# A transformer layer's second attention with one product for q, k and v, its loop written out, and layer norm and router placed inside its steps

## The chip, the cores and the metric

The kernel runs on one NeuronCore of a Trainium2 chip. The metric is device time in microseconds of one execution. The engines named below are PE (TensorE, the matrix products and the transposes), DVE (VectorE), ACT (ScalarE), POOL (GpSimd) and SP (SyncE, here only a queue of DMAs). Each engine works through its own instructions in the order of the program, and they meet at semaphores.

## What is computed

The reference embeds image patches and text tokens of 32 samples (36 + 32 = 68 tokens each, 2176 in all, 256 features), then applies an attention, a quantised feed-forward layer, a second attention and a mixture of experts, each on layer-normed input and added to the stream. The change touches the second attention and what lies between it and the experts:

```python
def _L1_attn_ref(ids, qkv_w, qkv_b, proj_w, proj_b):
    N_HEAD = 16
    qkv = ids @ qkv_w.T + qkv_b
    q, k, v = jnp.split(qkv, 3, axis=-1)
    wei = jnp.einsum('btd,bsd->bts', q, k)
    wei = jnp.where(tril, wei, jnp.float32(0.0))
    out_h = jnp.einsum('bts,bsd->btd', wei, v)
    out = jnp.tile(out_h, (1, 1, N_HEAD))
    return out @ proj_w.T + proj_b
...
h = h + _L1_attn_ref(_layernorm(h, axis=-1), ...)
h = h + _L1_ffn_ref(_layernorm(h, axis=-1), ...)
```

There is one head of 16 features and no softmax: the scores are masked and used as they are. The experts (`_L1_ffn_ref`) take the layer-normed stream, choose one of 8 experts per token by the largest of 8 logits (`Wr`, `br`), and apply two products of that expert.

## The kernel before

All is float32 in this part. The stream lies in SBUF as `hT`, features on partitions (2 blocks of 128), tokens along the free dimension. Work on tokens goes in 17 tiles of 128, taken in 8 pairs and one single tile (`LN_STEPS` = 9 steps of at most 256 tokens). The attention goes in 8 groups of 4 samples (272 tokens, `GROUPS`, `GN`). PSUM is used by hand as 8 banks.

Around the change the program runs through these parts:

- The second layer norm's end: `to_features(2)` (L1629 and after) transposes normalised pairs on PE, ACT writes them to `yT`. DVE then reduces the projection weight over its 16 repeats (`pj`, L1433), for which PE waits.
- The second attention. Per group, `y_group` (L1404) copies the group's tokens on DVE; PE makes q (`q_of7`, L1876, 16 output columns), k and v (`kv_of7`, L1883 and L1889; v per sample with the tokens as the stationary operand, so that v comes out with tokens on partitions), the scores (`weights7`, L1898), the weighted sum (`attend7`, L1907) and the projection (`project7`, L1915). ACT moves q, k and the sum from PSUM (L945, L949, L953), DVE masks the scores (L1414), adds the bias of v (L1409) and adds the projection to `hT` (L1421). On PE a step holds the scores of the group before, q of this one, the sum of the one before, k and v of this one, the projection of the one before. Groups 2 to 7 run in a hardware loop (`Fori`) of two groups on PE, DVE and ACT, with addresses worked out in registers.
- The third layer norm, behind the last group: `to_tokens(3)` (L1627) transposes all pairs to tokens on partitions, ACT writes them to `tm` (L770), DVE takes statistics (L1080, L1090 to L1097) in two halves of tiles (`HALVES`), POOL makes the reciprocal deviation by a power (L595, L597), DVE normalises each pair into one of two buffers (L1117).
- The router, pair by pair: PE transposes the normalised pair (`z_transposed`, L1950), ACT writes it to `zTs` (L786) and copies the normalised rows to `hT` (L789, semaphore `z_kept`), PE multiplies by `Wr` (L1958). SP stores each pair's normalised rows and stream rows to DRAM (L539, L540) when `z_kept` tells so. DVE adds the bias to all logits (L1453) and works out the routing.
- The experts: POOL gathers rows (L706), SP loads the expert's first weights, PE multiplies (L2003, L2014).

Each order is written out by hand, once per engine; the waits are semaphore counts. These lines show the step of PE:

```python
if not first:
    weights7(g - 1, 1 - par)
if not last:
    q_of7(g, par)
if not first:
    attend7(g - 1, 1 - par)
if not last:
    kv_of7(g, par)
if not first:
    project7(g - 1, 1 - par)
```

Of the kernel before, what the change touches and what calls it, by code (L numbers as in the profile page):

```python
# [49 lines left out]
         HALVES)  # L50
# [18 lines left out]
HS = 16  # L69
NREP = 16  # L70
# [33 lines left out]
def program(nc, a, out):  # L104

    ctx = ExitStack()
    with ctx:
# [35 lines left out]
        def last_experts():  # L143
# [121 lines left out]
        wqkv = sb("wqkv", [P, C * 3 * HS])  # L265
        wqkv_v = wqkv[:, :].rearrange("p (c n) -> p c n", c=C)
        bq1 = sb("bq1", [HS, 1])
        bk1 = sb("bk1", [HS, 1])
        bv1 = sb("bv1", [S, HS])
# [4 lines left out]
        r = Region(tm_t, 0, TILES * D)  # L274
        y7 = [r.take([C, GN]) for _ in range(2)]
        q7 = [r.take([GN], parts=HS) for _ in range(2)]
        k7 = [r.take([GN], parts=HS) for _ in range(2)]
        v7 = [r.take([GB, HS], parts=S) for _ in range(2)]
        w7 = [r.take([GB, S], parts=S) for _ in range(2)]
# [7 lines left out]
        z3 = hT_t[:, :].rearrange("p (t d) -> p t d", t=TILES)  # L287
# [6 lines left out]
        rev = r.take([E])  # L294
        thr = r.take([E, TILES])
# [6 lines left out]
        it24 = r.take([MAX_TILES, E])  # L302
        te = r.take([MAX_TILES])
        triu = r.take([P], BF16)
        onesb = r.take([P], BF16)
        r = Region(moe_w, HEAD_SLOT * WE, HEAD_SLOT * WE + C * FF)
        col_start = r.take([MAX_TILES])
        slot_row = r.take([P])
        tile_no = r.take([TILES])
# [49 lines left out]
        (a1_y, a1_qps, a1_kps, a1_q, a1_k, a1_vps, a1_v, a1_wps, a1_w, a1_ops, a1_o, a1_pps, a1_res) = [  # L359
            sem(n) for n in (  # L360
                "a1_y a1_qps a1_kps a1_q a1_k a1_vps a1_v a1_wps a1_w a1_ops a1_o a1_pps a1_res").split()]
        (z_kept, rt_c, rt_lgps, rt_lg, rt_step, rt_cntps, rt_pos, rt_te, rt_pps, rt_cb, z_out,
# [3 lines left out]
                "z_kept rt_c rt_lgps rt_lg rt_step rt_cntps rt_pos rt_te rt_pps rt_cb z_out "  # L366
# [15 lines left out]
        def zTps(par):  # L382
            return ps[:, 2 + par, :]

# [90 lines left out]
        def _(sp):  # L475
# [15 lines left out]
            for t, n in ((wqkv, "wqkv"), (bq1, "bq1"), (bk1, "bk1"), (bv1, "bv1"), (pjb, "pjb")):  # L491
                sp.dma_start(t[:, :], a[n]).then_inc(ld_a1, 16)
# [42 lines left out]
            for u in range(LN_STEPS):  # L535
                sp.wait_ge(z_kept, u + 1)
                lo, hi = 2 * u, 2 * u + pairs(u)
                rows = zs[lo * P:hi * P, :].rearrange("(t p) d -> p t d", p=P)
                sp.dma_start(rows[:, :, 0:D], z3[:, lo:hi]).then_inc(z_out, 16)  # L539
                sp.dma_start(rows[:, :, D:2 * D], tm[:, lo:hi]).then_inc(z_out, 16)  # L540
# [13 lines left out]
        def _(gp):  # L554
# [127 lines left out]
            ln_rstd_all(3)  # L682

# [17 lines left out]
                             pattern=[[1, P]], channel_multiplier=-1).then_inc(rt_c, 1)  # L701

# [26 lines left out]
        def _(act):  # L729
# [36 lines left out]
            def evac_tok(k):  # L766
                def step(u, par, n):
                    g = through(k, u)
                    act.wait_ge(ln_tokps, g + 1)
                    act.activation(tm_t[:, u * 2 * D:(u * 2 + n) * D], tokps(par)[:, 0:n * D],  # L770
                                   ACT.Copy).then_inc(ln_tok, 1)
                for u in range(LN_STEPS):
                    step(u, u % 2, pairs(u))

            def evac_zT(k):
                def step(u, par, n):
                    g = k * LN_STEPS + u
                    act.wait_ge(ln_zT, g + 1)
                    w = n * P
                    if k == 2:  # L780
                        src = zTps(par)[:, 0:C * w].rearrange("p (c n) -> p c n", c=C)
                        ins = act.activation(yT[:, :, u * 2 * P:u * 2 * P + w], src, ACT.Copy)
                    else:
                        wait(act, rt_lgps, u - 1)
                        src = zTps(par)[:, 0:C * w].rearrange("p (c n) -> p c n", c=C)
                        ins = act.activation(zTs[par][:, :, 0:w], src, ACT.Copy)  # L786
                    ins.then_inc(ln_out, 1)
                    if k == 3:
                        act.activation(hT_t[:, u * 2 * D:(u * 2 + n) * D], z[par][:, 0:n * D],  # L789
                                       ACT.Copy).then_inc(z_kept, 1)  # L790
                for u in range(LN_STEPS):
                    step(u, u % 2, pairs(u))
# [146 lines left out]
            evac_zT(2)  # L939


            def evac_q7(g, par):
                act.wait_ge(a1_qps, g + 1)
                wait(act, a1_wps, g - 1)
                act.activation(q7[par], ps[0:HS, 0, 0:GN], ACT.Identity, bias=bq1[:, 0:1]).then_inc(a1_q, 1)  # L945

            def evac_k7(g, par):
                act.wait_ge(a1_kps, g + 1)
                act.activation(k7[par], ps[0:HS, 1, 0:GN], ACT.Identity, bias=bk1[:, 0:1]).then_inc(a1_k, 1)  # L949

            def evac_o7(g, par):
                act.wait_ge(a1_ops, g + 1)
                act.activation(o7[par], ps[0:HS, 4, 0:GN], ACT.Copy).then_inc(a1_o, 1)  # L953

            act.wait_ge(ld_a1, 80)
            evac_q7(0, 0)
            evac_k7(0, 0)
            evac_q7(1, 1)
# [35 lines left out]
        def _(dve):  # L994
# [105 lines left out]
            def gather_stats(k):  # L1100

                for u in range(HALF):
                    stats(k, u, u % 2, 2)
# [1015 lines left out]
```

## Time and profile before

| what | before |
|---|---|
| median of 3 runs | 716.71 us (715.58 to 717.42) |
| the profiled execution's own time | 720.79 us |
| its span, first to last instruction | 719.0 us |
| mean granted clock of PE | 0.908 of full speed |
| busy share of the span: PE, DVE, ACT, POOL | 85%, 55%, 35%, 21% |

The page cuts the span into 40 slices; the attention and the router lie in slices 24 to 29. A share of the span says little here, since each part of the program has another limit: a stretch has to be read by itself, with a table of busy time by stretch, and then in order of time, where a row that begins behind an idle time names what ended it in brackets.

### The profile page before, as it was taken

The numbers are of one execution on the slowest core, as the hardware profiler recorded it, in microseconds if no ns is written. First come the engines' busy times: TensorE is split into PE (matmuls) and PEld (weight loads), VectorE is DVE, ScalarE is ACT, GpSimd is POOL, SyncE is SP. The second block draws the span as 40 slices with busy tenths as digits, with TensorE's granted clock in tenths as the row PEclk, the third lists the DMA queues.
The fourth block names the chain that finished last, engine by engine and source line by source line (L and its number), as shares of the span: only waits on it lengthen the run. The fifth ranks groups of instructions, "written<-read, shape, count | busy, mean of one in ns | idle before, by whom it ended". The sixth has DMA issues, their size and how long they took to land. (4 is left out here: it accounts for less than half of the span.)

```text
span 719.0 us, 11551 instructions
## 1 busy us (share of the span) xinstructions
PE 610.3 (85%) x3969; PEld 490.4 (68%) x3969; DVE 397.2 (55%) x950; ACT 251.2 (35%) x565; POOL 150.7 (21%) x198
## 2 busy tenths in 40 slices
PE   3985789988898798888887579997649999999995
PEld 2662567666676686777775446566639999999994
DVE  4466575777877849888776762235433323232221
ACT  0144445544554456545442232224202212121120
POOL 2011133433322312111111300003031323232211
PEclk9999799999999979999999868776559999999999
DMA  9702133223322200000000035003375555656410
GB/s 335 258 4 44 32 58 59 54 54 55 57 56 48 41 1 0 2 1 1 0 1 0 1 119 233 0 0 118 132 263 198 186 214 183 211 175 224 168 64 0
DMA packets 52150, 65.65 MB, mean 91 GB/s; under 512 B 39689, under 2 KB 44588, under 8 KB 47601
## 3 DMA queue, kind: packets, MB, share of 16 engines
q1 hardware_dynamic: 48664, 55.91, 25.2%
q0 software_dynamic: 3072, 8.53, 3.8%
q8 instruction: 32, 0.52, 0.3%
q10 hardware_dynamic: 360, 0.52, 0.2%
q14 instruction: 22, 0.17, 0.1%
HBM read 53.46 MB, written 12.41 MB: 92 GB/s over the span
## 5 line engine op out<-in xcount | busy, mean ns | idle before, releaser
L2003 PEld LDWEIGHTS ps<-yT,moe_w 128*128 128x128 f32 x768 | 91.7, 196 | 2.8 <-issue 1.7
L2003 PE MATMUL ps<-yT,moe_w 128*128 128x128 f32 x768 | 92.2, 279 | 1.1 <-ACT yT L975 1.1
L2014 PE MATMUL ps<-moe_w,yT 128*128 x384 | 86.7, 379 | 0.0
L2014 PEld LDWEIGHTS ps<-moe_w,yT 128*128 128x128 f32 x384 | 71.2, 190 | 8.7
L1790 PE MATMUL ps<-tm,moe_w 128*128 128x272 f32 x288 | 76.3, 413 | 0.8 <-DVE tm L1278 0.8
L1790 PEld LDWEIGHTS ps<-tm,moe_w 128*128 128x128 f32 x288 | 56.4, 201 | 13.3 <-DVE tm L1278 1.2
L975 ACT ACTIVATE yT<-ps 128x256 f32<-128x256 f32 x24 | 9.2, 384 | 153.6 <-PE ps L1992 153.6
L1519 DVE TENSOR_SCALAR yT<-ps,yT 128x128 f32<-128x128 f32 x96 | 27.0, 344 | 60.2 <-PE ps L2003 60.2
L636 POOL TENSOR_TENSOR moe_w<-moe_w 68x544 f32<-68x544 f32 x32 | 36.8, 1149 | 105.0 <-DVE moe_w L1181 105.0
L706 POOL DMA_INDIRECT hT<-normed_rows,inv x24 | 23.5, 981 | 133.5 <-DVE yT L1531 99.1
L1528 DVE TENSOR_TENSOR yT<-ps,wi 128x256 f32<-128x256 f32 x24 | 10.2, 424 | 63.4 <-PE ps L2014 63.4
L1197 DVE TENSOR_SCALAR tm<-ps,bk,hmask 128x272 f32<-128x272 f32 x64 | 31.4, 552 | 17.1 <-PE ps L1709 17.1
L1688 PE MATMUL ps<-moe_w 68*68 68x33 f32 x512 | 37.3, 229 | 2.2 <-ACT moe_w L802 2.1
L1559 PE MATMUL ps<-moe_w,wi 128*128 128x288 f32 x96 | 28.1, 456 | 12.0 <-DMA bproj<-in_b_proj 12.0
L888 ACT ACTIVATE moe_w<-ps,convb 128x272 f32<-128x272 f32 x48 | 23.1, 486 | 41.9 <-PE ps L1790 41.9
L1688 PEld LDWEIGHTS ps<-moe_w 68*68 68x68 f32 x512 | 35.5, 146 | 3.1 <-ACT moe_w L813 2.9
L1680 PE MATMUL ps<-moe_w 128*68 128x276 f32 x128 | 36.2, 405 | 1.3 <-ACT moe_w L829 1.0
L1648 PE MATMUL ps<-tm,moe_w 128*68 128x272 f32 x128 | 35.9, 404 | 0.9 <-ACT yT L750 0.9
L1559 PEld LDWEIGHTS ps<-moe_w,wi 128*128 128x128 f32 x96 | 20.4, 216 | 18.8 <-DMA bproj<-in_b_proj 12.0
L712 POOL DMA_INDIRECT out_rows<-yT,dest x24 | 24.3, 1011 | 37.7 <-DVE yT L1531 32.2
L813 ACT ACTIVATE moe_w<-ps 68x544 f32<-68x544 f32 x32 | 19.8, 620 | 34.1 <-PE ps L1671 34.1
L1822 PE MATMUL ps<-moe_w,wi 128*128 128x272 bf16 x128 | 17.6, 281 | 16.4 <-DVE moe_w L1335 13.4
(235 smaller groups left out, 1134.9 us busy)
## 6 DMA issues: line engine op xcount, KB each, us to landing
moe_w<-in_moe_w SPq DMA_DIRECT2D x32, 1024.0 KB, 5.3
shift<-moe_w SPq DMA_DIRECT2D x32, 146.6 KB
moe_w<-shift SPq DMA_DIRECT2D x32, 144.5 KB
moe_w<-in_patches SPq DMA_DIRECT2D x4, 864.0 KB, 12.6
moe_w<-in_w SPq DMA_DIRECT2D x2, 1024.0 KB, 17.4
normed_rows<-hT SPq DMA_DIRECT2D x8, 256.0 KB, 2.3
normed_rows<-tm SPq DMA_DIRECT2D x8, 256.0 KB, 2.7
wi<-in_b SPq DMA_DIRECT2D x1, 1024.0 KB, 15.7
```

The source lines that it names most:

```text
L636: gp.tensor_tensor(sx[b % 2], sx[b % 2], mx[b % 2].unsqueeze(2).to_broadcast([S, H, S]), ALU.subtract).then_inc(at_sub, 1)
L706: gp.indirect_dma_start(xt[i % X_BUFS], None, zs, bass.IndirectOffsetOnAxis(ap=inv[:, i:i + 1], axis=0)).then_inc(mo_xin[i % X_BUFS], 16)
L712: gp.indirect_dma_start(out, bass.IndirectOffsetOnAxis(ap=dest[:, i:i + 1], axis=0), ysb[i % 2], None, bounds_check=NTOK - 1, oob_is_err=F ...
L1197: ins = dve.tensor_scalar(kbd[g % 2][:, c].rearrange("p b (h n) -> p b h n", h=HC)[:, :, h], ps[:, 0, 0:GN].rearrange("p (b n) -> p b n", ...
L1519: ins = dve.tensor_scalar(hid[i % 2][:, j], ps[:, 2 * (i % 2) + 1, (j - FJ // 2) * P:(j - FJ // 2 + 1) * P], b1s[i % 2][:, j:j + 1], 0.0, ...
L1559: ins = pe.matmul(emb_ps(m), wproj[:, k, c * P:(c + 1) * P], patches[:, g, k], start=(k == 0), stop=(k == KP - 1))
L1648: ins = pe.matmul(ps[0:S, 4 + c, 0:HC * S], qu[g % 3][:, c, b % GB * S:(b % GB + 1) * S], kbd[g % 2][:, c, b % GB], start=True, stop=True)
L1680: ins = pe.matmul(ps[0:S, 2 + c, 0:HC * SP1], qv[g % 2][:, c, b % GB * S:(b % GB + 1) * S], pbd[:, c], start=True, stop=True)
L1688: ins = pe.matmul(ps[0:S, 1, h * (DH + 1):(h + 1) * (DH + 1)], prT[:, h], vaug[b % 2][:, h], start=True, stop=True)
L1790: ins = pe.matmul(ps[:, CONV_BANKS[n % 2], 0:GN], diag[:, PE_CHUNKS.index(j), k], uu[j // 2][:, j % 2, :, k:k + S], start=(k == 0), stop=( ...
L2003: ins = pe.matmul(ps[:, 2 * (i % 2) + j // 4, j % 4 * P:(j % 4 + 1) * P], w1[i % W1_BUFS][:, c * FF + j * P:c * FF + (j + 1) * P], xT[i % ...
L2014: ins = pe.matmul(ps[:, 4 + i % 2, 0:D], hid[i % 2][:, j], moe_w[:, bass.ds(e * WE + C * FF + j * D, D)], start=(j == 0), stop=(j == FJ - 1))
```

## The change

q, k and v of a group come from one product with 80 output columns: the weight is laid out with q at column 0, k at 32 and v at 64, padded with zeros, and one evacuation on ACT adds all biases (`s7`). DVE copies k down to partition 0, since the scores need q and k on the same partitions; v is transposed per sample on PE. The product reads `yT` directly, without a copy. The hardware loops are written out. The third layer norm's tile parts become pairs (the last holds three tiles), and its work is put into the attention's steps: at step s, the tokens and statistics of pair s - 2, the normalised transposes of pair s - 3, the router of pair s - 4. The normalised rows go to buffers of their own (`zb`), one per pair, and are stored from there, so the copy on ACT and `z_kept` go. Small buffers move, and POOL makes its index tables ahead of the third layer norm's powers. The logits move in PSUM bank 4 behind the columns that the weighted sum uses.

```diff
-         HALVES)
+         (*((t, t + 2) for t in range(0, TILES - 3, 2)), (TILES - 3, TILES)))
...
+K_AT, V_AT, QKV = 32, 64, 80
...
+        def tokens_ps(u):
+            return ps[:, 7 if u < PAIRS else 3, :]
+        def normed_ps(u):
+            return ps[:, {PAIRS - 1: 5, PAIRS: 6}.get(u, 1), :]
...
-                sp.wait_ge(z_kept, u + 1)
+                sp.wait_ge(ln_z, 2 * LN_STEPS + u + 1)
```

On POOL `ln_rstd_all(3)` moves behind the index tables. ACT's new order:

```diff
+            for s in range(GROUPS + 1):
+                if s > 1:
+                    evac_tok7(s - 2)
+                if s > 0:
+                    evac_o7(s - 1)
+                if s < GROUPS:
+                    evac_s7(s)
+                if s > 2:
+                    evac_z7(s - 3)
+            evac_tok7(PAIRS - 1)
+            evac_tok7(PAIRS)
+            for u in range(PAIRS - 2, LN_STEPS):
+                evac_z7(u)
```

DVE's copy of k and its new order:

```diff
+            def keys7(g):
+                dve.wait_ge(a1_s, g + 1)
+                dve.tensor_copy(k7[g % 2], s7[g % 2][K_AT:K_AT + HS]).then_inc(a1_k, 1)
...
+            for s in range(GROUPS + 1):
+                if s > 0:
+                    mask7(s - 1)
+                    values7(s - 1)
+                if s > 1:
+                    stats(3, s - 2, 0, 2)
+                if s < GROUPS:
+                    keys7(s)
+                if s > 1:
+                    moments(3, s - 2)
+                if s > 0:
+                    add7(s - 1)
+                if s > 1:
+                    normalise7(s - 2)
+            stats(3, PAIRS - 1, 0, 2)
+            stats(3, PAIRS, 0, 1)
+            moments(3, PAIRS - 1)
+            normalise7(PAIRS - 1)
+            normalise7(PAIRS)
```

PE's new product, the transposes of v, the start of the token transposes, and the new order:

```diff
+            def qkv7(g):
+                pe.wait_ge(ln_out, 2 * LN_STEPS + min(g + 2, LN_STEPS))
+                wait(pe, a1_s, g)
+                for c in range(C):
+                    ins = pe.matmul(ps[0:QKV, 0, 0:GN], wqkv_v[:, c], yT[:, c, g * GN:(g + 1) * GN],
+                                    start=(c == 0), stop=(c == C - 1))
+                ins.then_inc(a1_sps, 1)
...
+            def values7(g):
+                pe.wait_ge(a1_s, g + 1)
+                wait(pe, a1_v, g)
+                for b in range(GB):
+                    ins = pe.transpose(ps[0:S, 2, b * HS:(b + 1) * HS], s7[g % 2][V_AT:QKV, b * S:(b + 1) * S],
+                                       ident[V_AT:QKV, V_AT:QKV])
+                ins.then_inc(a1_vps, 1)
...
+            def tokens7(u):
+                pe.wait_ge(a1_res, min(u + 1, GROUPS))
+                if u < PAIRS:
+                    pe.wait_ge(ln_tok, through(3, u))
...
+            for s in range(GROUPS + 1):
+                if s > 0:
+                    weights7(s - 1)
+                    values7(s - 1)
+                if s > 3:
+                    router(s - 4)
+                if s > 1:
+                    tokens7(s - 2)
+                if s > 0:
+                    attend7(s - 1)
+                if s < GROUPS:
+                    qkv7(s)
+                if s > 2:
+                    normed7(s - 3)
+                if s > 0:
+                    project7(s - 1)
+            tokens7(PAIRS - 1)
+            tokens7(PAIRS)
+            router(PAIRS - 3)
+            normed7(PAIRS - 2)
+            router(PAIRS - 2)
+            normed7(PAIRS - 1)
+            normed7(PAIRS)
+            router(PAIRS - 1)
+            router(PAIRS)
```

How the instructions stand on PE in one step of the attention. Before, one half of the hardware loop's body: scores (L1898), q (L1876), sum (L1907), k (L1883), v (L1889), projection (L1915).

```order
L1898 MATMUL ps<-tm 68x68 x4
L1873 REGISTER_ALU
L1876 MATMUL ps<-tm,wqkv 16x272 x2
L1907 MATMUL ps<-tm 16x68 x4
L1883 MATMUL ps<-tm,wqkv 16x272 x2
L1889 MATMUL ps<-wqkv,tm 68x16 x8
L1915 MATMUL ps<-tm,pj 128x272 x2
```

After, one full step: scores (L1873), transposes of v (L1880), router (L1928), tokens (L1907), sum (L1889), the product of q, k and v (L1862), normalised transposes (L1919), projection (L1897).

```order
L1873 MATMUL ps<-moe_w 68x68 x4
L1880 MATMUL ps<-ident,moe_w 68x16 x4
L1928 MATMUL ps<-wr,yT 128x8 x4
L1907 MATMUL ps<-ident,hT 128x128 x4
L1889 MATMUL ps<-moe_w 16x68 x4
L1862 MATMUL ps<-yT,wqkv 80x272 x2
L1919 MATMUL ps<-ident,moe_w 128x128 x4
L1897 MATMUL ps<-moe_w,pj 128x272 x2
```

One wide product and the eight products of v have left the step; eight large transposes, four small ones and four router products have come into it. (A product of float32 is two passes in the trace, a transpose one.)

On DVE, the same step before: mask (L1414), bias of v (L1409), the copy of a group (L1404), the add to the stream (L1421).

```order
L1414 TENSOR_TENSOR tm<-ps,cmask 68x272
L1407 REGISTER_ALU
L1409 TENSOR_TENSOR tm<-ps,bv 68x64
L1404 ISA
L1404 COPY tm<-yT 128x544
L1421 ISA
L1421 SCALAR_TENSOR_TENSOR hT<-ps,pjb,hT 128x272
L1421 ISA
L1421 SCALAR_TENSOR_TENSOR hT<-ps,pjb,hT 128x272
```

After: mask (L1391), values (L1397), statistics of a pair (L1077), copy of k (L1386), the six small operations (L1087 to L1094), the add (L1404), the normalising (L1412).

```order
L1391 TENSOR_TENSOR moe_w<-ps,cmask 68x272
L1397 COPY moe_w<-ps 68x64
L1077 BN_STATS bn<-tm 128x6 x2
L1386 COPY moe_w<-moe_w 16x272
L1087 TENSOR_TENSOR bsum<-bn 128x2
L1088 TENSOR_TENSOR bsum<-bn 128x2
L1089 TENSOR_TENSOR bsum<-bn 128x2
L1091 SCALAR_TENSOR_TENSOR bsum<-bsum 128x2
L1092 TENSOR_SCALAR mean<-bsum 128x2
L1094 SCALAR_TENSOR_TENSOR var<-bsum 128x2
L1404 SCALAR_TENSOR_TENSOR hT<-ps,pjb,hT 128x272 x2
L1412 TENSOR_SCALAR moe_w<-tm,mean,rstd 128x256 x2
```

The mask of the next group now stands behind the normalising of a pair, which waits for POOL; the copy of k, for which the next scores wait, stands behind the statistics.

Behind the loop PE has, before, all 34 token transposes and then the router (L1950, L1958):

```order
L1627 MATMUL ps<-ident,hT 128x128 x34
L1950 MATMUL ps<-ident,z 128x128 x8
L1958 MATMUL ps<-wr,yT 128x8 x4
L1950 MATMUL ps<-ident,z 128x128 x4
L1958 MATMUL ps<-wr,yT 128x8 x4
```

and after, what is left of both:

```order
L1907 MATMUL ps<-ident,hT 128x128 x6
L1928 MATMUL ps<-wr,yT 128x8 x4
L1919 MATMUL ps<-ident,moe_w 128x128 x4
L1928 MATMUL ps<-wr,yT 128x8 x4
L1919 MATMUL ps<-ident,moe_w 128x128 x6
L1928 MATMUL ps<-wr,yT 128x8 x6
```

Of nine pairs, the token transposes of two, the normalised transposes of three and the router products of four are left behind the loop.

## Rows read from the trace of the kernel before

**Rows 1.** Stretches: us, busy PE, PEld, DVE, ACT, POOL; clock, DMA, GB/s.

```profile
425.18:482.22 57.04, 55.71 (x357) 34.35 (x358) 14.20 (x39) 10.74 (x24) 0.00 (x0) 0.74 0.28 111
...
491.31:513.53 22.22, 21.25 (x102) 20.95 (x102) 6.21 (x17) 9.50 (x18) 3.09 (x10) 0.50 0.61 201
```

**Rows 2.** Timeline, PE, attention loop: start, us, what, idle before.

```profile
425.18 1.97 PE L1876 MATMUL ps<-tm,wqkv 128*16 128x272 f32 x4 [4.08 <-DVE tm L1404]
426.95 2.02 PE L1883 MATMUL ps<-tm,wqkv 128*16 128x272 f32 x4
428.90 1.42 PE L1889 MATMUL ps<-wqkv,tm 128*68 128x16 f32 x16
...
431.80 0.64 PE L1907 MATMUL ps<-tm 68*16 68x68 f32 x8
432.28 1.08 PE L1883 MATMUL ps<-tm,wqkv 128*16 128x272 f32 x4
433.29 1.16 PE L1889 MATMUL ps<-wqkv,tm 128*68 128x16 f32 x16
434.38 1.18 PE L1915 MATMUL ps<-tm,pj 16*128 16x272 f32 x4
435.40 0.65 PE L1898 MATMUL ps<-tm 16*68 16x68 f32 x8
435.98 1.71 PE L1876 MATMUL ps<-tm,wqkv 128*16 128x272 f32 x4
...
441.15 1.18 PE L1915 MATMUL ps<-tm,pj 16*128 16x272 f32 x4
```

**Rows 3.** Timeline of DVE ahead of the loop and in it.

```profile
420.29 4.40 DVE L1433 TENSOR_REDUCE pj<-moe_w 16x256 f32<-16x4096 f32 x1
424.62 0.77 DVE L1404 COPY tm<-yT 128x544 f32<-128x544 f32 x2
...
435.60 0.91 DVE L1421 SCALAR_TENSOR_TENSOR hT<-ps,pjb,hT 128x272 f32<-128x272 f32 x2 [0.54 <-PE ps L1915]
436.42 0.43 DVE L1414 TENSOR_TENSOR tm<-ps,cmask 68x272 f32<-68x272 f32 x1
```

**Rows 4.** Shorter stretches, PE alone: us, busy, granted clock, DMA.

```profile
413.40:418.80 5.40, 5.40 (x24) 0.50 0.00 0
419.10:421.20 2.10, 1.83 (x11) 0.97 0.00 0
429.60:436.10 6.50, 6.50 (x65) 1.00 1.01 425
490.90:512.00 21.10, 19.85 (x97) 0.50 0.57 190
```

**Rows 5.** Timeline of PE behind the loop.

```profile
495.65 1.09 PE L1950 MATMUL ps<-ident,z 128*128 128x128 f32 x4
496.53 1.72 PE L1958 MATMUL ps<-wr,yT 128*128 128x8 f32 x8
498.10 1.09 PE L1950 MATMUL ps<-ident,z 128*128 128x128 f32 x4
```

**Rows 6.** Lines by form, 424 to 515 us: DVE and ACT.

```profile
L1117 DVE TENSOR_SCALAR z<-tm,mean,rstd 128x256 f32<-128x256 f32 x17 | 6.2, 409 | 11.0 <-ACT hT L789 10.7 <-POOL rstd L597 0.3
...
L786 ACT ACTIVATE yT<-ps 128x512 f32<-128x512 f32 x8 | 4.8, 597 | 12.7 <-PE ps L1950 12.7
...
L949 ACT ACTIVATE tm<-ps,bk 16x272 f32<-16x272 f32 x8 | 3.8, 478 | 9.5 <-PE ps L1883 9.5
```

**Rows 7.** DVE, six small operations that finish mean and variance.

```profile
490.22:491.05 0.83, 0.74 (x6) 0.92 0.00 0
```

**Rows 8.** POOL, lines by form, whole span.

```profile
L597 POOL TENSOR_TENSOR rstd<-ve,neg_half 128x2 f32<-128x2 f32 x8 | 6.0, 748 | 0.7
```

**Rows 9.** Timeline of DVE: the logits.

```profile
513.53 0.30 DVE L1453 TENSOR_TENSOR lg<-ps,br 128x136 f32<-128x136 f32 x1 [5.30 <-PE ps L1958]
```

**Rows 10.** Timeline of POOL: the first gather of the experts.

```profile
527.47 1.29 POOL L706 DMA_INDIRECT hT<-normed_rows,inv  x1 [32.91 <-DVE dest L1512]
```

More of the change, by code:

```diff
@@ L308, in program @@
         slot_row = r.take([P])
+        rev = r.take([E])
+        thr = r.take([E, TILES])
+        it24 = r.take([MAX_TILES, E])
+        triu = r.take([P], BF16)
+        onesb = r.take([P], BF16)
         tile_no = r.take([TILES])
@@ L764, in _, with evac_zT @@
                 evac_normed(u)
[L766 to L792, printed above, removed]
+            def evac_zT(u):
+                par, n = u % 2, pairs(u)
+                act.wait_ge(ln_zT, 2 * LN_STEPS + u + 1)
+                w = n * P
+                src = zTps(par)[:, 0:C * w].rearrange("p (c n) -> p c n", c=C)
+                act.activation(yT[:, :, u * 2 * P:u * 2 * P + w], src, ACT.Copy).then_inc(ln_out, 1)
             def exps(b):
@@ L955, in _ @@
[L955 to L958, printed above, removed]
-            evac_o7(0, 0)
-            evac_k7(1, 1)
-            with act.Fori(1, GROUPS // 2) as i:
-                for par in range(2):
-                    evac_q7(2 * i + par, par)
-                    evac_o7(2 * i + par - 1, 1 - par)
-                    evac_k7(2 * i + par, par)
-            evac_o7(GROUPS - 1, 1)
-            evac_tok(3)
-            evac_zT(3)
+            for u in range(LN_STEPS):
+                evac_zT(u)
@@ new lines, in evac_s7, with evac_o7, evac_tok7 @@
+            def evac_s7(g):
+                act.wait_ge(a1_sps, g + 1)
+                wait(act, a1_vps, g - 1)
+                act.activation(s7[g % 2], ps[0:QKV, 0, 0:GN], ACT.Identity, bias=b_qkv[:, 0:1]).then_inc(a1_s, 1)
+            def evac_o7(g):
+                act.wait_ge(a1_ops, g + 1)
+                wait(act, a1_pps, g - 1)
+                act.activation(o7[g % 2], ps[0:HS, 4, 0:GN], ACT.Copy).then_inc(a1_o, 1)
+            def evac_tok7(u):
+                act.wait_ge(ln_tokps, through(3, u) + 1)
+                n = pairs(u)
+                act.activation(tm_t[:, u * 2 * D:(u * 2 + n) * D], tokens_ps(u)[:, 0:n * D],
+                               ACT.Copy).then_inc(ln_tok, 1)
@@ new lines, in evac_z7 @@
+            def evac_z7(u):
+                act.wait_ge(ln_zT, 3 * LN_STEPS + u + 1)
+                wait(act, rt_lgps, u - 1)
+                w = pairs(u) * P
+                act.activation(zTs[u % 2][:, :, 0:w], normed_ps(u)[:, 0:C * w].rearrange("p (c n) -> p c n", c=C),
+                               ACT.Copy).then_inc(ln_out, 1)
+            act.wait_ge(ld_a1, 48)
+            for s in range(GROUPS + 1):
[7 more added lines that the diff above has]
+                    evac_z7(s - 3)
```

227 lines of the change are left out of this document (77 added, 150 removed).

## Prediction

> **What bounds the kernel now.** I read the stretches first, then the order of PE, then the waits of the other engines inside those stretches. Between the first product of the second attention (425.18 us) and the logits (513.53 us, [rows 9]) the kernel does two things one behind the other. In the first stretch, 57.04 us, PE is busy for 55.71 us while DVE has 14.20 us of work and ACT 10.74 us [rows 1]: the eight groups are bound by PE's own sequence, at a mean granted clock of 0.74. The reader is to see that the rows of PE follow each other without an idle share, and that the same four passes take 1.97 us near 425 us and 1.08 us near 432 us: the clock alternates between its two levels, 1.2 and 2.4 GHz [rows 2]. Then 31.3 us (482.22 to 513.53) go to layer norm and router, which start when the last group has been added. In the last 22.22 us of it PE has 21.25 us of transposes and router products at the low clock, nearly all behind one another, and DVE and ACT wait for it and for each other [rows 1]. What the change is worth must be read from these 88 us. The experts behind them begin with a gather that waits for the last routing result on DVE, not for a store or a weight load [rows 10], so time saved ahead of the logits moves everything behind them.
>
> **What a step costs PE.** I take the distance from a group's start to the next one's, which leaves out the overlapping ends. At the high level: product for k 1.01 us, v (16 short passes) 1.09, project 1.02, weights 0.58, attend 0.48 [rows 2]. At the low level q takes 1.77 and k 1.95 [rows 2], so low is 1.93 times high for k, and q is 0.92 at the high level. The step before is 0.58 + 0.92 + 0.48 + 1.01 + 1.09 + 1.02 = 5.10 us high and 1.93 times that, 9.84 us, low. With half the time at either level that makes 2 / (1/5.10 + 1/9.84) = 6.72 us; from project to project the trace has 6.77 us [rows 2]. So this way of counting holds.
>
> **Removed from a step.** One of the two wide products (q and k now share four passes, 80 columns out instead of 16; the passes stream the same 272 columns, so I take k's 1.01 high, 1.95 low) and the 16 passes of v. The copy of the group on DVE (0.77 us for two, [rows 3]) and one evacuation on ACT (0.48 us, [rows 6]) go too; neither engine is the bound, so they count nothing.
>
> **Added to a step.** Four transposes for v with 16 columns (a quarter of v's 16 passes: 0.27 us high, 0.52 low). Four token transposes and four normalised ones: four of these take 0.88 us at the low level (495.65 to 496.53), 0.46 high; router products of one pair take 1.57 us low (496.53 to 498.10), 0.82 high [rows 5]. A full step is then 0.58 + 0.27 + 0.82 + 0.46 + 0.48 + 1.01 + 0.46 + 1.02 = 5.10 us high and 9.8 low. **PE's step keeps its length**: what the merged product saves, the third layer norm and the router fill again.
>
> **What DVE adds.** Its step now holds two statistics and two normalising operations (0.41 us each, [rows 6]), the six small operations (0.83 us, [rows 7]), a copy of k to other partitions, the mask (0.43) and the add (0.91) [rows 3]. The copy is not in the trace. It moves half of what one copy of [rows 3] moves, so at most 0.42 us and not under 0.15, the small operations' mean; I take 0.3. All this is some 4.3 us, under a step. But it stands in one order with waits, and that makes a loop between the engines: attend, product, evacuation (0.48), copy of k (0.3), small operations (0.83), the power on POOL (0.75, [rows 8], with a short addition ahead of it, some 1.0), normalise (0.74), mask (0.43), values (0.2), next attend. With hand-offs of some 0.06 us this is 0.48 + 1.01 + 0.48 + 0.3 + 0.83 + 1.0 + 0.74 + 0.43 + 0.2 + 0.4 = 5.9 us at the high clock and 7.3 if attend and product fall into a low part. So at the high clock PE will idle for 0.8 us ahead of attend; mixed, I put a full step at 7.1 us, between PE's 6.7 and the loop's 7.3.
>
> **The sum.** PE still waits for the reduction of the projection weight on DVE, which ends at 424.69 us [rows 3]; the first product starts at 424.75. Step 0 is a product at the low clock, its evacuation and the copy: 1.97 + 0.48 + 0.3 and hand-offs, 3.2 us. Step 1, low, without token work: 1.12 + 0.52 + 0.3 of waiting for the mask + 0.93 + 1.95 + 1.97 = 6.8. Step 2 adds token transposes and loses the wait: 7.4. It is then 442.15. Step 3 has no router yet, 6.6; steps 4 to 7 take 4 x 7.1 = 28.4; step 8 has no product, 5.9: 483.05. The last add takes 1.0 with its hand-off, 484.05. So the loop ends about where it ended before (482.22). Then the **tail**, at the low clock, through PE: six token transposes 1.3, router 1.6, four transposes 0.9, a wait for an evacuation (0.60, [rows 6]) 0.8, router 1.6, six transposes 1.3, wait 0.8, routers 1.6 and 0.8, drain and the eight hand-offs some 1.6: 12.3 us where 31.3 stood. Evacuation, statistics, power and normalising of the last three tiles (some 5 us) lie beside PE's 4.9 us of routers, older pairs and their wait, so little of them shows. The logits start at 496.4 instead of 513.5: **17.2 us less**. The reordered stores of the rows leave earlier on SP's queue, pair by pair, instead of behind a copy on ACT that DVE waited 10.7 us for [rows 6]; POOL's index tables are made before the loop instead of behind it, where nobody waits for them. Both at nothing: the work that hides them is the routing, since the gather starts 14 us behind the logits and waits for DVE [rows 9, 10]; without that cover the last pair's two stores would show.
>
> The profiled execution took 720.79 us with a span of 719.0; this gives 703.6. The median of the runs is 716.71, so I forecast **699.5 us**.
>
> **The clock, and a rule against this.** From 413.4 to 418.8 us PE did nothing but transposes, at the low level, and then the clock was high (0.97 from 419.1); products held it high from 429.6 to 436.1; transposes alternating with router products left it low for 21 us [rows 4]. The new step mixes all of these, and I cannot derive the share of either level, only bound it by all high and all low. The Trainium skill, "TensorE: Matmul & The Clock Gate", Part 4 (PE-mode transpose), says that transposes do not count as busy for the clock, so filling steps with them would leave PE low; by that rule rival (c) below, 714.1 us, would be the likeliest. The rise behind transposes alone at 419 us disagrees with it [rows 4], so (c) gets less.
>
> **Rivals.**
> (a) The clock alternates as now: 699.5; alone 692 to 706. Chance 0.67.
> (b) High clock from step 3 on: the loop between the engines binds at 5.9 us. 442.15 + 5.2 + 4 x 5.9 + 4.6 + 1.0 and a tail of 8.7 (half the PE work, but then the last tiles' statistics and power show) is 485.3: 28.2 us less, 688.5. For it: wide products alone held the clock high for 6.5 us [rows 4]. Against: the present loop, with no idle PE at all, alternates. 0.14.
> (c) Low clock throughout: step 3 8.3, four at 9.8, step 8 7.9, add 1.0 and tail 12.3 on 442.15: 510.9, only 2.6 us less, 714.1. For it: the 21 low us of [rows 4]. 0.12.
> (d) Slower: DVE's loop becomes the bound, because the rstd power on POOL and the copy of k cost far more beside the other work than alone, and mask and attend stand behind normalise. To eat the whole gain a full step must take (515.7 - 13.3 - 442.15) / 5.8 = 10.4 us; at 11.0 it is 5.7 us slower, 722.4. Against: the parts sum to 5.9 and 7.3. 0.04.
> (e) The experts turn out to wait for something else ahead of them (stores, weights), and the gain is lost there: 716.7. Against it [rows 10]. 0.03.
>
> **Numbers.** Differences under 0.3% (2.1 us) cannot be told from none. (a), (b) and (c) are faster, 0.93; (e) is the same, 0.03; (d) slower, 0.04. The range that leaves out some 2 in 10 goes from 687, which takes in (b), to 710, between (a) and (c).
>
> **What would show it.** Right: the stretch from first product to last add 56 to 62 us with PE idle a little ahead of attend; logits 12 to 13 us behind the last add; unchanged experts. Wrong: a mean clock in the loop under 0.6 or over 0.85 (then (c) or (b)); DVE idle on POOL's power ahead of the normalising for over a microsecond a step (d); the first gather waiting for a DMA (e).

## The result, and the profile after

The changed kernel takes 709.88 us (median of 4 runs, 701.62 to 710.69) beside 717.07 us for the kernel before, measured with it: a ratio of 0.9885, 95% interval 0.9841 to 0.9929. It is faster, by 7.2 us by the medians and some 8 by the ratio, where 17.2 were forecast. The time lies inside the forecast's range, 0.1 us from its upper end; the gain is under half of what the steps promised. Ratios and intervals in this document leave out the executions that took over 1.5% longer than the fastest one of their kernel, medians take all of them. The profiled execution took 710.69 us (span 708.8), 10.1 less than that of before, and 7.1 more than the 703.6 that the steps gave for it.

Read the stretches first. This is the table by stretch of the kernel after, step by step from the first product of q, k and v to the logits (columns as in [rows 1]; each step begins with the scores of a group), and then the same loop as one stretch, to the end of the last add.

```profile
424.50:427.72 3.22, 2.07 (x4) 0.88 (x5) 0.29 (x1) 0.48 (x1) 0.00 (x0) 0.50 0.69 219
427.72:434.62 6.90, 6.15 (x28) 4.00 (x29) 0.86 (x3) 0.87 (x2) 0.00 (x0) 0.50 1.01 421
434.62:440.69 6.07, 5.97 (x34) 4.01 (x32) 2.59 (x8) 1.47 (x3) 0.00 (x0) 0.61 1.01 426
440.69:449.71 9.02, 7.20 (x38) 4.89 (x37) 4.32 (x21) 2.07 (x4) 1.88 (x4) 0.62 0.20 70
449.71:457.97 8.26, 8.26 (x45) 6.40 (x44) 3.55 (x14) 2.02 (x4) 0.00 (x0) 0.59 0.20 65
457.97:466.54 8.57, 8.12 (x45) 5.77 (x44) 4.04 (x17) 2.06 (x4) 1.86 (x4) 0.61 0.18 61
466.54:474.92 8.38, 8.38 (x45) 6.51 (x44) 3.62 (x14) 2.06 (x4) 0.00 (x0) 0.59 0.19 63
474.92:483.41 8.49, 8.00 (x45) 5.76 (x44) 4.03 (x16) 2.06 (x4) 1.86 (x4) 0.62 0.20 65
483.41:492.40 8.99, 8.03 (x41) 6.02 (x39) 4.41 (x17) 1.58 (x3) 0.93 (x2) 0.50 0.18 58
492.40:503.50 11.10, 9.97 (x44) 9.07 (x44) 3.49 (x14) 2.34 (x5) 1.12 (x2) 0.50 0.35 120
...
424.53:492.39 67.86, 62.19 (x316) 44.21 (x316) 27.69 (x109) 14.68 (x29) 6.53 (x14) 0.58 0.37 140
```

Against [rows 1]: the tail behind the last add, 31.3 us before, is 11.1 us. But the loop, 57.04 us at a mean clock of 0.74, is now 67.86 us at 0.58, of which PE is busy for 62.19 (55.71 before), and a full step takes 8.26 to 8.57 us. So 20 us went and 11 came back. In two of the four full steps PE is busy without a gap (8.26 of 8.26) and still at 0.59.

The timeline of PE over two full steps of the kernel after (start, duration, line, operation, operands; in brackets the idle time ahead and who ended it):

```profile
449.71 0.77 PE L1873 MATMUL ps<-moe_w 16*68 16x68 f32 x5
...
453.50 1.09 PE L1889 MATMUL ps<-moe_w 68*16 68x68 f32 x8
454.52 2.06 PE L1862 MATMUL ps<-yT,wqkv 128*80 128x272 f32 x4
456.42 0.61 PE L1919 MATMUL ps<-ident,moe_w 128*128 128x128 f32 x4
456.95 1.18 PE L1897 MATMUL ps<-moe_w,pj 16*128 16x272 f32 x4
457.97 0.46 PE L1873 MATMUL ps<-moe_w 16*68 16x68 f32 x5
...
458.55 1.06 PE L1928 MATMUL ps<-wr,yT 128*128 128x8 f32 x8
459.47 0.76 PE L1907 MATMUL ps<-ident,hT 128*128 128x128 f32 x4
460.69 1.07 PE L1889 MATMUL ps<-moe_w 68*16 68x68 f32 x8 [0.46 <-DVE moe_w L1391]
461.68 2.10 PE L1862 MATMUL ps<-yT,wqkv 128*80 128x272 f32 x4
...
464.57 2.18 PE L1897 MATMUL ps<-moe_w,pj 16*128 16x272 f32 x4
466.54 0.77 PE L1873 MATMUL ps<-moe_w 16*68 16x68 f32 x5
```

The high level comes once in two steps (from 456.42 into the token transposes at 459.47: normalised transposes 0.61, projection 1.18, scores 0.46, router 1.06); nearly all else, the wide product of both groups among it (2.06 and 2.10), is low. After the high stretch PE reaches attend before the mask is there. DVE says why, in its timeline of the kernel after:

```profile
458.17 0.91 DVE L1404 SCALAR_TENSOR_TENSOR hT<-ps,pjb,hT 128x272 f32<-128x272 f32 x2
459.37 0.73 DVE L1412 TENSOR_SCALAR moe_w<-tm,mean,rstd 128x256 f32<-128x256 f32 x2 [0.29 <-POOL rstd L605]
460.02 0.43 DVE L1391 TENSOR_TENSOR moe_w<-ps,cmask 68x272 f32<-68x272 f32 x1
```

Add, wait for POOL's power (0.29), normalising, and only then the mask: the loop between the engines that the prediction described, with the 0.46 us of idle PE ahead of attend.

Behind the loop all is as forecast. The timelines of the kernel after answer to [rows 9, 10]. First DVE's, the logits:

```profile
503.50 0.30 DVE L1441 TENSOR_TENSOR lg<-ps,br 128x136 f32<-128x136 f32 x1 [4.99 <-PE ps L1928]
```

Then POOL's, the first gather:

```profile
517.44 1.29 POOL L714 DMA_INDIRECT hT<-normed_rows,inv  x1 [20.02 <-DVE dest L1500]
```

Both came forward by 10.03 us, the difference of the two executions (10.10) but for 0.07; the gather still waits for DVE's last routing result. No gain was lost in the experts.

### The profile page after: what moved, and what is told of

Same layout as the page of the kernel before. It is cut to its first block and busy times, and to the rows that moved or that the text cites. A ratio compares the mean times of both kernels' runs of the same rounds, so it can differ in the third digit from the quotient of the medians.

```text
span 708.8 us, 11278 instructions
## 1 busy us (share of the span) xinstructions
PE 600.0 (85%) x3841; PEld 484.5 (68%) x3841; DVE 400.1 (56%) x986; ACT 243.1 (34%) x548; POOL 154.4 (22%) x210
```

## The experiments

Four theories. **A**: the loop is bound by PE's own work, and lost time because the clock is granted high too rarely; too little of PE's work runs over all 128 rows. **B**: it is bound by the chain through DVE, ACT and POOL. **C**: the transposes do not count as busy, and hold the clock low. **D**, formed after order_dve: a wait ahead of attend costs more than its own length, because the clock falls with it. Each run changes one thing in the kernel after, unless it says otherwise; line numbers shift by a few. All loops are from the first wide product to the last add in the profiled execution.

| run | median, us (runs) | ratio to before, 95% interval | loop, us | clock in it | loop's end to last router product, us |
|---|---|---|---|---|---|
| before | 717.07 (4) | 1 | 57.04 | 0.74 | 31.3, to the logits |
| after | 709.88 (4) | 0.9885 (0.9841 to 0.9929) | 67.86 | 0.58 | 10.97 |
| after_again | 707.59 (6) | 0.9883 (0.9825 to 0.9940) | 67.45 | 0.55 | 10.97 |
| rows | 691.57 (6) | 0.9665 (0.9612 to 0.9718) | 55.62 | 0.75 | 9.93 |
| twice | 710.95 (12) | 0.9822 (0.9766 to 0.9878) | 67.73 | 0.73 | 10.97 |
| matmul_t | 709.40 (12) | 0.9886 (0.9846 to 0.9925) | 67.06 | 0.65 | 13.44 |
| order_dve | 699.98 (6) | 0.9762 (0.9727 to 0.9798) | 58.57 | 0.65 | 10.97 |
| apart | 721.66 (12) | 1.0061 (1.0035 to 1.0088) | 56.84 | 0.51 | 34.49 |
| rows2 | 691.77 (6) | 0.9619 (0.9570 to 0.9667) | 50.79 | 0.87 | 9.93 |
| rows2_order | 685.00 (6) | 0.9560 (0.9526 to 0.9594) | 45.65 | 0.89 | 9.92 |
| order_wait | 710.27 (12) | 0.9887 (0.9852 to 0.9922) | 70.98 | 0.55 | 10.97 |
| transposes2 | 702.08 (6) | 0.9779 (0.9733 to 0.9825) | 61.67 | 0.71 | 12.28 |
| before_rows | 703.54 (6) | 0.9792 (0.9749 to 0.9836) | 45.52 | 0.96 | 30.11 |

The kernel before, measured again beside each set of runs, had medians of 716.00 (after_again to matmul_t), 717.43 (order_dve to rows2_order) and 717.37 us (the last three).

**after_again: the change once more.**

> The changed kernel once more, as the base for the other runs of this batch and for the spread between its executions (701.6 to 710.7 us so far). Theory A (clock): the new loop is bound by PE's own work, and what differs between executions is the share of time at the high clock; a run of 702 us should show a higher mean granted clock than one of 710, and the loop (first product to last add) 68 us at a mean clock near 0.6. Theory B (chain): the loop is bound by the chain attend, product, evacuation, copy of k, small operations, power, normalise, mask; then the profile would show PE idle ahead of attend for a microsecond or more in nearly every step.

Measured: the profiled execution took 701.40 us, 9.3 less than the first one, and its stretch of the loop reads

```profile
415.81:483.26 67.45, 63.72 (x316) 45.23 (x316) 27.70 (x109) 14.63 (x29) 6.55 (x14) 0.55 0.37 141
```

The expectation missed: the loop is as long as before (67.45 to 67.86), and not at a higher clock. The 9 us lie ahead of it: the first product starts at 415.81 instead of 424.53. These two executions of one kernel differ in the parts ahead of the change, so loops are compared within a trace, and totals by medians and ratios.

**rows: the projection on 128 rows.** 112 rows of zeros more, the same columns streamed.

```diff
-        pj = sb("pj", [HS, D])
+        pj = sb("pj", [P, D])
...
-        o7 = [r.take([GN], parts=HS) for _ in range(2)]
+        o7 = [r.take([GN]) for _ in range(2)]
...
+                if u == 3:
+                    dve.memset(pj[:, :], 0.0)
+                    for t in o7:
+                        dve.memset(t, 0.0)
...
```

> The projection's operands get 128 rows instead of 16, the 112 new ones zero (pj and o7 are cleared once, while DVE waits for transposes ahead of the loop). The passes stream the same columns, so at a given clock PE takes as long as before. Theory A (the clock is low because too little of PE's time goes to products over all rows): the mean clock of the loop rises from 0.59 to 0.75 or more, a full step falls from 8.4 us to 6 to 7, and the kernel takes 692 to 699 us. Theory B (chain through DVE, ACT and POOL): the step stays over 8 us whatever the clock, the kernel within 2 us of the change. Theory C (transposes do not count as busy, and that is what keeps the clock low): the projection alone changes little, 706 to 711.

The stretches of this kernel, loop and tail:

```profile
413.95:469.57 55.62, 49.23 (x316) 35.39 (x316) 27.66 (x109) 14.62 (x29) 6.52 (x14) 0.75 0.45 171
469.57:479.50 9.93, 8.21 (x44) 7.39 (x44) 3.50 (x15) 2.34 (x5) 1.12 (x2) 0.65 0.40 134
```

The timeline of its PE, the projection at the high and near the low level:

```profile
447.49 1.08 PE L1901 MATMUL ps<-moe_w,pj 128*128 128x272 f32 x4
...
466.60 2.02 PE L1901 MATMUL ps<-moe_w,pj 128*128 128x272 f32 x4
```

As theory A had it: 12 us less in the loop with the same 316 records on PE, the clock from 0.58 to 0.75, and 691.57 us, a little under the lowest that it gave. The projection costs what it did at either level (1.18 and 2.18 us on 16 rows); what the zeros buy is the clock of everything around it. The Trainium skill, "TensorE: Matmul & The Clock Gate", section on why this matters for your kernels, says that a product over few rows takes the time of one over 128: here it does, 1.18 beside 1.08 us. The same section of the Trainium skill names idle gaps between PE's bursts of products as what drops the clock; here PE's idle time stayed (55.62 - 49.23 = 6.39 us, 5.67 in the change) and the clock rose, so PE's rows are a further cause.

**twice: the wide product issued twice.**

```diff
-                for c in range(C):
+                for c in (*range(C), *range(C)):
                     ins = pe.matmul(ps[0:QKV, 0, 0:GN], wqkv_v[:, c], yT[:, c, g * GN:(g + 1) * GN],
```

> Each group's wide product is issued twice into the same bank, the second time over the first: eight times four passes more for PE, 1.0 us a group at the high clock and 1.95 at the low one. By PE's work at an unchanged clock the kernel is 12 to 16 us slower, 722 to 726 us. By theory B (chain, in which the product stands) it is 8 to 16 us slower, too. By theory A the added work lifts the clock: mean clock of the loop 0.75 or more, and the kernel within 4 us of the change (706 to 714) although PE does some 60% more wide passes than the change needs.

The loop of this kernel, as one stretch:

```profile
421.86:489.59 67.73, 61.57 (x348) 42.34 (x348) 27.84 (x109) 14.57 (x29) 6.52 (x14) 0.73 0.37 140
```

It holds 32 passes more than the change's (348 for 316), 8 to 15.6 us of work, and is no longer: 67.73 us, at 0.73 (0.75 was expected). The kernel's median stays within theory A's bounds (710.95; the ratio, 0.9822, would put it lower still), far from the 722 to 726 of a count of work. B alone falls: with the product twice as long in the chain the time did not move.

**matmul_t: the transposes as products with the identity.** `pe.transpose(out, x, ident)` becomes `pe.matmul(out, x, ident, start=True, stop=True)` for tokens and normalised rows.

> The transposes of tokens and of normalised rows (eight a step) are issued as ordinary products with the identity, same operands, same shapes. Theory C (transposes do not count as busy for the clock): now they count, the loop's clock rises to 0.75 or more and the kernel takes 695 to 703 us. Theory A (they counted all along): the clock of the loop stays near 0.6 and the kernel within 3 us of the change.

The loop of this kernel, as one stretch:

```profile
419.13:486.19 67.06, 64.05 (x368) 49.49 (x368) 27.64 (x109) 14.69 (x29) 6.52 (x14) 0.65 0.38 142
```

Inconclusive. The time is theory A's (709.40), but the premise was wrong: each product takes two passes where a transpose takes one (368 records for 316), so the rise to 0.65 may come from the added work. PE's idle time fell too (67.06 - 64.05 = 3.01 us, 5.67 in the change): the longer token work covers the wait ahead of attend. transposes2, below, parts the two.

**order_dve: the normalising behind the next mask.**

```diff
                 if s > 0:
                     mask7(s - 1)
                     values7(s - 1)
+                if s > 2:
+                    normalise7(s - 3)
...
                 if s > 0:
                     add7(s - 1)
-                if s > 1:
-                    normalise7(s - 2)
+            normalise7(PAIRS - 2)
```

> On DVE the normalising of a pair moves from the end of a step behind mask and values of the next one, so attend no longer stands behind the power on POOL and the normalising; PE's work and its order are unchanged. In the profiled loop of the change PE idled ahead of attend or of the token transposes for some 3.7 us in all (0.93, 0.90 and 0.46 to 0.49 in two later steps, and 1 us in the first steps). Theory A (clock): at most these 3.7 us, so 0 to 4 us less than the change (704 to 708 beside its 707.6), loop 64 to 68 us. Theory B (chain): 0.74 us and the power are taken out of every one of seven steps, 5 to 10 us less, 698 to 703, loop 58 to 63 us.

The loop and one full step of this kernel:

```profile
419.66:478.23 58.57, 55.56 (x316) 38.68 (x316) 27.72 (x109) 14.63 (x29) 6.54 (x14) 0.65 0.43 162
...
451.17:457.98 6.81, 6.81 (x46) 5.02 (x45) 3.78 (x15) 2.05 (x4) 0.96 (x3) 0.75 0.23 77
...
444.37:471.58 27.21, 27.21 (x177) 20.05 (x176) 15.10 (x60) 8.18 (x16) 3.84 (x9) 0.75 0.24 79
```

The last row is its four full steps together. The same table for one full step of the kernel before, from one projection's start to the next one's:

```profile
441.15:447.92 6.77, 6.77 (x46) 4.19 (x44) 1.83 (x5) 1.34 (x3) 0.00 (x0) 0.75 0.02 7
```

9 us less in the loop, where theory A allowed 3.7: A's size falls, and B's numbers (58 to 63 us, 698 to 703) hold. But PE's idle time fell by 2.7 us only (67.86 - 62.19 = 5.67 before, 58.57 - 55.56 = 3.01 now); the other 6.6 us are PE's own busy time, 62.19 to 55.56 for the same 316 records. The full step has no idle PE, 6.81 us, at a clock of 0.75: the high level now comes in every step, as it did in the kernel before (6.77 us at 0.75). That is theory D, and order_wait tests it.

**apart: half of the change.** One product for q, k and v in the unrolled loop; layer norm and router behind it, on PE for each pair `tokens7(u)`, `router(u - 3)`, `normed7(u - 2)`, on ACT and DVE likewise.

> Only one half of the change: q, k and v by one product per group in the unrolled loop, and the third layer norm and the router behind the loop, still pair by pair. PE's attention step is then 3.36 us high and 6.5 low by the prediction's count, in place of 5.10 and 9.84. If the clock kept the mean 0.74 that the loop before had, the loop would take some 40 to 46 us and the kernel 700 to 707. Theory A: what is left of PE's work goes mostly to products over 16 and 68 rows, so the loop falls to the low level almost throughout (mean under 0.6) and takes 52 to 58 us, as long as before; with 31 to 37 us behind it the kernel takes 712 to 722, no better than before. Half of the work is gone and the clock gives it back.

The stretches of this kernel, its loop and what stands behind:

```profile
415.41:472.25 56.84, 49.54 (x228) 31.98 (x228) 14.12 (x40) 6.95 (x16) 0.00 (x0) 0.51 0.28 111
472.25:506.74 34.49, 30.40 (x133) 26.70 (x132) 17.55 (x82) 10.21 (x18) 7.64 (x16) 0.50 0.39 130
```

The timeline of its PE, attend with the wait ahead of it and the wide product of one group, low as in nearly every one:

```profile
447.12 1.06 PE L1884 MATMUL ps<-moe_w 68*16 68x68 f32 x8 [0.71 <-DVE moe_w L1388]
448.11 2.10 PE L1857 MATMUL ps<-yT,wqkv 128*80 128x272 f32 x4
```

Theory A's numbers, but not all of its account: the loop lost a wide product and 16 passes per group and takes 56.84 us, as before (57.04), at a clock of 0.51. The clock is only part of the reason. PE is busy for 6.2 us less (49.54 for 55.71) and idles for 6.0 more (7.30 for 1.33), most of it ahead of attend, which waits some 0.7 us for the mask or the values in every group. At the old clock the work that is left would take some 37 us (an estimate, 55.71 x 3.36 / 5.10): so some 13 us went to the clock and 6 to the wait. Whether the clock fell by the missing products or by the wait, this run can't tell apart. The kernel is 0.6% slower than before. Merging the products alone is worth nothing here.

**rows2: 80 rows for the copy of k too.** `k7` gets 80 rows, cleared like `o7`, and the scores' product takes `s7[g % 2][:, at]` in place of its first 16 rows.

> As the run with 128 rows for the projection, and the copy of k gets 80 rows in place of 16 too (the new ones zero), so the weights product works on 80 rows. Theory A: mean clock of the loop a little above 0.75, the loop 51 to 55 us, 687 to 691 us. If the added rows of the first run worked by something else than the clock (the projection itself being faster, for instance), nothing more is gained: loop 55 to 56 us.

The loop of this kernel, as one stretch:

```profile
422.15:472.94 50.79, 44.33 (x316) 33.74 (x316) 27.49 (x109) 14.52 (x29) 6.55 (x14) 0.87 0.50 187
```

In this trace the loop takes 50.79 us at 0.87, a little under the expected 51 to 55. The kernel's time does not show it: 691.77 beside 691.57 us, and intervals that overlap. At this clock the wait ahead of attend is still there, as PE's timeline shows:

```profile
458.09 0.63 PE L1893 MATMUL ps<-moe_w 68*16 68x68 f32 x8 [0.54 <-DVE moe_w L1395]
...
463.90 0.63 PE L1893 MATMUL ps<-moe_w 68*16 68x68 f32 x8 [0.53 <-DVE moe_w L1395]
```

The step between the two takes 5.81 us.

**rows2_order: both, and DVE's new order.**

> Both sets of filled rows and DVE's new order together. At the high clock PE's step is 5.1 us and the chain through DVE some 5.9, so there the order should matter more than in the change alone: theory A expects the loop at 45 to 51 us with a mean clock of 0.8 or more, and the kernel at 681 to 688 us; if the order matters as little as at the low clock, 687 to 691.

The loop of this kernel, as one stretch:

```profile
417.28:462.93 45.65, 42.23 (x316) 32.52 (x316) 27.02 (x108) 14.35 (x29) 6.40 (x14) 0.89 0.55 208
```

The timeline of its PE, the router's products in two steps that follow each other:

```profile
442.54 1.06 PE L1933 MATMUL ps<-wr,yT 128*128 128x8 f32 x8
...
447.76 1.06 PE L1933 MATMUL ps<-wr,yT 128*128 128x8 f32 x8
```

As expected: 685.00 us, 4.4% less than before, where the change alone gives 1.2%. A full step at the high level takes 5.22 us, 0.59 less than in rows2: where the rows keep the clock high, a wait of 0.54 us costs about its own length. It is the best version of this study.

**order_wait: order_dve with a wait put back.** Ahead of each mask, DVE makes the masked copy three times more.

```diff
+                for t in spare:
+                    dve.tensor_tensor(t, ps[0:S, 3, 0:GN].rearrange("p (b n) -> p b n", b=GB),
+                                      cmask[:, :].unsqueeze(1).to_broadcast([S, GB, S]), ALU.mult)
```

> DVE's new order as in the run order_dve, with a wait put back that is none of the chain's: ahead of each mask DVE makes the same masked copy three times more into spare buffers (some 1.05 us). In order_dve mask and values were done 0.48 us ahead of attend at the high clock, so PE now waits some 0.6 us there, as it did in the change (0.46 to 0.49); at the low clock PE still waits for nothing. If a wait costs its own length (rival): five high steps by 0.6 us, 3 us more than order_dve, loop 61 to 62.5 us, kernel 702 to 704. Theory D (a wait also costs the clock: in the change the high level came in every second step, without the waits in every step): loop 65 to 69 us at a mean clock of 0.55 to 0.60, kernel 706 to 711, the whole gain of the new order gone.

The loop of this kernel, as one stretch:

```profile
419.90:490.88 70.98, 64.65 (x316) 46.03 (x316) 36.10 (x133) 14.73 (x29) 6.55 (x14) 0.55 0.35 134
```

The timeline of its DVE, the added work and the mask behind it:

```profile
457.21 1.12 DVE L1393 TENSOR_TENSOR moe_w<-ps,cmask 68x272 f32<-68x272 f32 x3
458.26 0.43 DVE L1395 TENSOR_TENSOR moe_w<-ps,cmask 68x272 f32<-68x272 f32 x1
```

The timeline of its PE, attend in step 2 and in the step of the DVE rows above:

```profile
433.89 1.06 PE L1894 MATMUL ps<-moe_w 68*16 68x68 f32 x8 [0.54 <-DVE moe_w L1395]
...
458.92 1.07 PE L1894 MATMUL ps<-moe_w 68*16 68x68 f32 x8 [0.60 <-DVE moe_w L1395]
```

Theory D, and more than it asked: the loop is longer by 12.4 us (58.57 to 70.98), at a mean clock of 0.55, and the kernel takes 710.27 us. The added waits themselves (0.60 us in every second full step and, against the expectation, 0.54 and more in steps 1 to 3 at the low clock) come to 3.3 us: PE idles for 6.33 us, 3.01 in order_dve. The other 9.1 us are PE's busy time for the same 316 records, which goes from 55.56 to 64.65 us. The rival, which has only the idle time, is far off.

**transposes2: every transpose issued twice.** `for c in range(C)` becomes `for c in (*range(C), *range(C))` in `tokens7` and `normed7`.

> Every transpose of tokens and of normalised rows is issued twice, the second over the first, still as a transpose. The run matmul_t took two passes for each of its products where a transpose takes one, so it added PE work besides; this run adds the same number of passes as transposes. Theory A (transposes count as busy as products do): loop and clock as in matmul_t, 65 to 69 us at 0.60 to 0.70, kernel 706 to 713. Theory C (they do not count): the clock does not rise over the change's 0.55 to 0.58, and eight passes a step at 0.11 to 0.22 us each lengthen the loop by 8 to 14 us: 75 to 82 us, kernel 716 to 724.

The loop of this kernel, as one stretch:

```profile
423.67:485.34 61.67, 58.66 (x368) 44.29 (x368) 27.67 (x109) 14.68 (x29) 6.52 (x14) 0.71 0.41 154
...
453.37:480.67 27.30, 27.30 (x210) 22.03 (x209) 15.11 (x60) 8.21 (x16) 3.71 (x8) 0.88 0.23 78
```

The second row is four full steps, from attend to attend. Theory C falls. With 52 transposes more in the loop it is 6 us shorter than the change's, at 0.71 instead of 0.58, and the kernel is faster (702.08 us; its interval of 0.9733 to 0.9825 lies below the change's first, 0.9841 to 0.9929, and touches the second, from 0.9825). Part of this is the wait: as in matmul_t the longer token work covers it, and PE idles for 3.01 us, as in order_dve. But against order_dve, which has no wait in its full steps either, four steps with eight transposes more in each take 27.30 us beside 27.21, at 0.88 beside 0.75; theory C leaves no room for that. Theory A had the sign of the clock right, but expected no gain in time. Why the same number of passes as products (matmul_t) gave 0.65 and no gain stays open.

**before_rows: the filled rows in the kernel before.**

> The kernel before, with its projection on 128 rows in the same way (112 of them zero). Theory A: its loop was at a mean clock of 0.74 already, thanks to two wide products and 16 short passes over 128 rows per group; the filled rows lift it to 0.85 to 1, the loop from 57 us to 46 to 52, the kernel to 706 to 712. The stretch behind it (31.3 us) keeps its length. Rival: the rows worked in the changed loop by something of its own; here the loop stays at 56 to 57 and the kernel at 715 to 718.

The loop of this kernel and what stands behind it, to the last router product:

```profile
422.18:467.70 45.52, 44.26 (x360) 28.20 (x360) 14.19 (x39) 10.94 (x25) 0.00 (x0) 0.96 0.34 139
467.70:497.81 30.11, 25.02 (x128) 23.67 (x128) 13.58 (x47) 13.76 (x27) 5.67 (x12) 0.60 0.44 147
```

Theory A, with a larger effect than expected: 45.52 us at 0.96, and 703.54 us, by the medians less than the change itself. Between this run and rows lies the change alone, with filled rows in both: loop and tail go from 75.6 to 65.6 us, the ratio from 0.9792 to 0.9665 (9 us). With DVE's new order and the rows for k it goes to 0.9560, 17 us.

## Why the prediction was wrong

**The step that failed** is "mixed, I put a full step at 7.1 us", and in it the assumption, taken from "half the time at either level", that the clock alternates in the new loop as in the old. The full steps took 8.42 us on average, since the high level came for a fifth of the time. By term, forecast and measured:

| term | forecast, us | measured, us |
|---|---|---|
| first product starts at | 424.75 | 424.53 |
| steps 0, 1, 2 | 3.2, 6.8, 7.4 | 3.2, 6.9, 6.1 |
| step 3 | 6.6 | 9.0 |
| steps 4 to 7 | 28.4 | 33.7 |
| step 8 with the last add | 6.9 | 9.0 |
| tail to the logits | 12.3 | 11.1 |
| logits at | 496.4 | 503.5 |

**The prices held, the share did not.** The two step lengths of the forecast were 5.10 us high and 9.8 low. With a clock of 0.60 in the full steps the high share is (0.60 - 0.50) / 0.50 = 0.2, and 1 / (0.2/5.10 + 0.8/9.8) = 8.3 us, beside 8.42 measured with 0.46 us of waiting in every second step. With the half of the time that I assumed it is 6.7, and order_dve, whose step has a clock of 0.75, takes 6.81. At the high level alone rows2_order takes 5.22. So the mechanism (PE's step keeps its length, the tail goes) was right, and one factor, the share of the high clock, was mis-sized. The sign that the prediction itself named for trouble, a mean loop clock under 0.6, came true.

**The wait was seen and priced too low.** The prediction found the loop between the engines and gave it 0.8 us of idle PE at the high level. It idled for 0.46; but order_wait shows that such a wait costs the clock as well. order_dve takes it away, gains 9 us in the loop and has in its full steps the clock that the kernel before had there, 0.75. So what took the high level out of the full steps is shown, the waits. The rows that PE's products work on hold the clock down in both kernels: filled with zeros they lift the loop's clock from 0.74 to 0.96 before and from 0.58 to 0.75 after, and with the rows of k filled too a wait costs little more than itself (rows2 beside rows2_order). Why the clock answers to waits and rows as it does stays open.

**The rivals.** The outcome lies between (a) and (c): the clock was low for 80% of the full steps, not throughout. For (b) the prediction said that wide products alone held the clock high for 6.5 us; that stretch holds scores, sums and projections over 16 and 68 rows as well [rows 2]. (d) and (e) did not happen: in the step shown DVE waited 0.29 us for POOL's power, not a microsecond, and the gather moved with the logits. The rule of the Trainium skill, "TensorE: Matmul & The Clock Gate", Part 4 (PE-mode transpose), that transposes do not count as busy for the clock, would have given the right direction (a lower clock) for a reason that the runs refute: transposes2 added transposes alone, and its full steps ran at 0.88 where order_dve's ran at 0.75.

**What was right:** steps 0 and 1 within 0.1 us, the tail within 1.2, the experts unchanged, stores and index tables at nothing. The loop's start, 424.53 for 424.75, is luck: in after_again the same kernel began it at 415.81. That the median fell inside the range, by 0.1 us, is luck too, since the range reached that far for rival (c).

## What to carry to other kernels

A product that is removed can take a share of the clock with it: twice put one back into every group, and the loop kept its length while its clock went from 0.58 to 0.73. Where the granted clock of a stretch is between the two levels, price a change there at both levels and ask whether what is left keeps PE as full in rows and as free of waits; here the same 316 passes took from 42.23 to 64.65 us of PE's busy time. Products over 16 rows may be filled with zero rows at no cost in passes, and this alone was worth 13.8 us in the kernel before and 16.0 in the changed one (medians, each beside the kernel without them measured at the same time). And keep what waits for a slow side chain (a power on POOL, a normalising) behind what PE needs next: with waits of about half a microsecond in every second step, and two longer ones in step 3, the loop took 9 us longer here than without. Where filled rows kept the clock high, such a wait cost little more than its own length (0.59 us for 0.54).

## What the runs showed of the hardware

- Work that is thrown away can shorten the time: 52 transposes issued a second time made the loop 6 us shorter (61.67 for 67.86 us, with PE's idle time down from 5.67 to 3.01), and 32 wide passes issued a second time cost nothing (67.73).
- A short wait can cost far more than its length in the clock: without it the high level came in every full step (6.81 us), with a wait of 0.46 us in every second one (16.83 us for two), and 3.3 us of waits put back made the loop 12.4 us longer. With the rows filled a wait of 0.54 us cost 0.59.
- Two executions of the same kernel reached the loop at 415.81 and 424.53 us, with nearly equal loops behind it (67.45 and 67.86): 8.7 of the 9.3 us between them (701.40 and 710.69) come from parts ahead of the change. For the other executions this is not shown.
